# A graph layer on one core: more of adj's first block begun while h is still being made

## The diff under test

Nine of the twenty rounded groups of h are made by VectorE and not by ScalarE; there are four h stages and not two; and h's products and turned features use other PSUM banks, so that the three banks of d_ps are free for adj. During h, ScalarE issues ten quarters of the first four pieces one at a time, from group 4 on; VectorE turns five parts of adj (at groups 17, 19, 25, 26, 27); ScalarE rounds three of them (at 21, 28, 29) and GpSimd subtracts one, after its fourteenth remainder of h. TensorE does ten and six spare transposes at the start, and a spare activation loads ScalarE's table there. The features are still issued by SyncE in the same order. In block 0 ScalarE issues later loads behind its rounding and not ahead of it.

```diff
-EARLY = (26, 28)
-FIRST_LOADS = (12, 17, 21, 25)
+EARLY = (17, 19, 25, 26, 27)
+EARLY_LEFT = 18
+EARLY_HIGHS = (21, 28, 29)
+EARLY_LOW = 13
+FIRST_LOADS = {4: ((0, 0),), 6: ((0, 2),), 8: ((0, 1),), 10: ((0, 3),), 13: ((1, 2),), 16: ((1, 3),), 19: ((2, 2),), 22: ((2, 3),),
+               25: ((3, 2),), 28: ((3, 3),)}
+ROUND_BY_DVE = 9
+STAGES = 4
+WARM = (10, 6)
...
-        h_stage = [t[:, 0:PART, :] for t in xy]
+        h_stage = [stages[:, s, :, :] for s in range(STAGES)]
...
-        featT_ps = [d_ps[:, 2 * ROWS:3 * ROWS], small_ps[:, :]]
-        h_ps = [d_ps[:, s * ROWS:(s + 1) * ROWS] for s in range(2)]
+        featT_ps = [y_ps[:, :], small_ps[:, :]]
+        h_ps = [t[:, :] for t in acc]
...
+        def wait_h_high(eng, count):
+            eng.wait_ge(h_high_by_dve, min(count, ROUND_BY_DVE))
+            if count > ROUND_BY_DVE:
+                eng.wait_ge(h_high_by_act, count - ROUND_BY_DVE)
...
-                    load_piece(sp, k, row, rows, (0, 1))
+                    load_piece(sp, k, row, rows, [q for q in range(NQ) if q not in BY_ACT[k]] if is_first(n) and k < RAWS else (0, 1))
                     if k == X_LOAD:
-                        if isinstance(n, int) and n < 2:
-                            sp.wait_ge(h_low_done, NS)
...
             for i in range(NS):
-                pool.wait_ge(h_high_done, i + 1)
-                nc.gpsimd.tensor_tensor(h_low[:, i, :, :], h_stage[i % 2], h_high[:, i, :, :].bitcast(FP32),
+                wait_h_high(pool, i + 1)
+                nc.gpsimd.tensor_tensor(h_low[:, i, :, :], h_stage[i % STAGES], h_high[:, i, :, :].bitcast(FP32),
                                         ALU.subtract).then_inc(h_low_done, 1)
+                if i == EARLY_LOW:
+                    low_part(ON_POOL[0], ROWS, 0)
...
+            def warm(count):
+                for i in range(count):
+                    nc.tensor.transpose(d_ps[:, (i % 2) * P:(i % 2 + 1) * P], ident[:, :], ident[:, :])
+            warm(WARM[0])
             pe.wait_ge(w_loaded, 32)
             for w in range(2):
                 last = nc.tensor.transpose(wT_ps[:, w * P:(w + 1) * P], w_nat[:, w, :], ident[:, :])
             last.then_inc(wT_done, 1)
+            warm(WARM[1])
...
-                        pe.wait_ge(h_biased, ENDS[k])
+                        pe.wait_ge(h_biased, max(ENDS[k], NP - 1))
                         ready = sum(q < ENDS[k] for q in SPLIT)
-                        pe.wait_ge(h_high_done, ready)
+                        wait_h_high(pe, ready)
                         pe.wait_ge(h_low_done, ready)
...
+            act.wait_ge(eps_set, 1)
+            nc.scalar.activation(std[:, 0:1], eps[:, 0:1], ACT.Copy)
...
             for g in range(NP):
                 copy_featT(g)
-                if g >= 2 and g - 2 in SPLIT:
+                if g >= 2 and g - 2 in SPLIT[ROUND_BY_DVE:]:
                     split_h(SPLIT.index(g - 2))
                 if g == 6:
...
-                for k, at in enumerate(FIRST_LOADS):
-                    if g == at:
-                        load_piece(act, k, 0, ROWS, (2, 3))
+                for k, q in FIRST_LOADS.get(g, ()):
+                    load_piece(act, k, 0, ROWS, (q,))
+                if g in EARLY_HIGHS:
+                    act.wait_ge(turned, SPLIT[EARLY_HIGHS.index(g)] + 1)
+                    high_part(EARLY_HIGHS.index(g), ROWS, 0)
...
+                    if last_of_piece and not is_first(n):
+                        load_next(k, row, rows, n)
+                    if is_first(n) and s == HIGHS - 1:
+                        act.wait_ge(h_low_done, NS)
+                    if not (is_first(n) and s < len(EARLY_HIGHS)):
+                        high_part(s, rows, n)
...
-                    wait(dve, h_low_done, i - 1)
-                    dst = h_stage[i % 2]
+                    wait(dve, h_low_done, i - STAGES + 1)
+                    dst = h_stage[i % STAGES]
...
+                if g in SPLIT[:ROUND_BY_DVE]:
+                    dve.wait_ge(h_biased, g + 1)
+                    nc.vector.tensor_copy(h_high[:, i, :, :], dst).then_inc(h_high_by_dve, 1)
...
-                    if is_first(n) and SPLIT.index(p) == ON_DVE[0]:
-                        dve.wait_ge(h_biased, NP)
...
-                    if not (is_first(n) and p < ENDS[0]):
+                    if not (is_first(n) and p < len(EARLY)):
```

More of the change, by code:

```diff
@@ L98, in gnn_layer @@
     assert sum(nb for _, _, nb in PIECES) == SECTIONS * WIDTH and max(LOW_AFTER) < NP
+    BY_ACT = [[] for _ in range(RAWS)]
+    for loads in FIRST_LOADS.values():
+        for k, q in loads:
+            BY_ACT[k].append(q)
     ctx = ExitStack()
@@ L117, in gnn_layer @@
         raw = [sb(f"raw{s}", [P, G, PIECE * Q]) for s in range(RAWS)]
-        high = [sb(f"high{s}", [P, PART, G, Q], FP32R) for s in range(HIGHS)]
+        base = -(-nc.sbuf_base // 32) * 32
+        high = [sb(f"high{HIGHS - 1}", [P, PART, G, Q], FP32R)]
+        high = [sb(f"high{s}", [P, PART, G, Q], FP32R) for s in range(HIGHS - 1)] + high
+        stages = nc.alloc_sbuf_tensor_at("stages", [P, STAGES, PART, P], FP32, offset=base)
+        assert STAGES * P <= G * Q
         h_high = sb("h_high", [P, NS, PART, P], FP32R)
@@ L148, in gnn_layer @@
         left_turn = xT_ps[2 * Q:3 * Q, :].rearrange("p (g i) -> p g i", g=G)
-        FEAT_SLOT = 2
         TILE = G * Q
         slots_flat = adjT[:, :, :, :].rearrange("p b g i -> p (b g i)")
-        FEAT_AT = [FEAT_SLOT * PART * TILE + s * WIDTH * P for s in range(SECTIONS + 1)]
+        FEAT_AT = [SLOTS * PART * TILE - (SECTIONS - s) * WIDTH * P for s in range(SECTIONS + 1)]
         feat = [slots_flat[:, FEAT_AT[s]:FEAT_AT[s + 1]].rearrange("p (b f) -> p b f", f=P) for s in range(SECTIONS)]
         featT = [t[:, 0:PART * P].rearrange("p (b f) -> p b f", f=P) for t in (xT, actT)]
-        featT_ps = [d_ps[:, 2 * ROWS:3 * ROWS], small_ps[:, :]]
-        h_ps = [d_ps[:, s * ROWS:(s + 1) * ROWS] for s in range(2)]
+        featT_ps = [y_ps[:, :], small_ps[:, :]]
+        h_ps = [t[:, :] for t in acc]
         wT_ps = xT_ps[:, 0:2 * P]
-        featT_left_ps = y_ps[:, 0:P]
-        h_left_ps = y_ps[:, P:2 * P]
+        featT_left_ps = xT_ps[:, 2 * P:3 * P]
+        h_left_ps = xT_ps[:, 3 * P:4 * P]
+        assert PART * TILE + 5 * P <= FEAT_AT[0]
         staging = slots_flat[:, PART * TILE:PART * TILE + 5 * P]
@@ L190, in gnn_layer @@
         h_biased = sem("h_biased")
-        h_high_done = sem("h_high_done")
+        h_high_by_dve = sem("h_high_by_dve")
+        h_high_by_act = sem("h_high_by_act")
         h_low_done = sem("h_low_done")
@@ L310, in _, with low_part @@
             nc.gpsimd.memset(raw[0][0:Q, :, 0:Q - LEFT], 0.0).then_inc(ahead_zeroed, 1)
+            def low_part(s, rows, n):
+                g = rows // Q
+                lo, hi = place(SPLIT[s])
+                pool.wait_ge(high_done, n * NS + s + 1)
+                nc.gpsimd.tensor_tensor(lows[:, lo:hi, 0:g, :], adjT[:, lo:hi, 0:g, :],
+                                        high[s % HIGHS][:, :, 0:g, :].bitcast(FP32), ALU.subtract).then_inc(low_by_pool, 1)
             for i in range(NS):
-                pool.wait_ge(h_high_done, i + 1)
-                nc.gpsimd.tensor_tensor(h_low[:, i, :, :], h_stage[i % 2], h_high[:, i, :, :].bitcast(FP32),
+                wait_h_high(pool, i + 1)
+                nc.gpsimd.tensor_tensor(h_low[:, i, :, :], h_stage[i % STAGES], h_high[:, i, :, :].bitcast(FP32),
                                         ALU.subtract).then_inc(h_low_done, 1)
+                if i == EARLY_LOW:
+                    low_part(ON_POOL[0], ROWS, 0)
             def low_parts(row, rows, n, par):
-                g = rows // Q
                 for s in ON_POOL:
[L320 to L323, removed]
+                    if not (is_first(n) and s == ON_POOL[0]):
+                        low_part(s, rows, n)
             over_blocks(pool, low_parts)
@@ L452, in split_h, with high_part @@
                 act.wait_ge(h_biased, SPLIT[i] + 1)
-                nc.scalar.activation(h_high[:, i, :, :], h_stage[i % 2], ACT.Copy).then_inc(h_high_done, 1)
+                nc.scalar.activation(h_high[:, i, :, :], h_stage[i % STAGES], ACT.Copy).then_inc(h_high_by_act, 1)
+            def high_part(s, rows, n):
+                g = rows // Q
+                p = SPLIT[s]
+                source = d_turn[:, :, 0:g, :] if PARTS[p][1] == "D" else adjT[:, place(p)[0]:place(p)[1], 0:g, :]
+                wait_high(act, n, s)
+                nc.scalar.activation(high[s % HIGHS][:, :, 0:g, :], source, ACT.Copy).then_inc(high_done, 1)
             for g in range(NP):
                 copy_featT(g)
-                if g >= 2 and g - 2 in SPLIT:
+                if g >= 2 and g - 2 in SPLIT[ROUND_BY_DVE:]:
                     split_h(SPLIT.index(g - 2))
@@ L470, in _ @@
                     split_h(SPLIT.index(g))
-            act.wait_ge(eps_set, 1)
             act.wait_ge(b_loaded, 32)
```

(18 more changed lines are left out.)

## The computation

```
h   = item_feat @ W_item.T + b_item          # 10000 x 128
b   = x @ W_user.T + b_user
y   = x + relu(adj @ h + b)                  # adj is 10000 x 10000
out = (y - mean(y)) / sqrt(var(y) + 1e-5)    # over the 128 features of each row
```

## The kernel as it stood

| | before |
|---|---|
| time, median of three runs | 1216.76 us (1216.14 to 1217.9) |
| time of the profiled execution | 1216.14 us |
| its span | 1214.2 us |
| TensorE busy | 1189.9 us (98%) |
| GpSimd busy | 1108.2 us (91%) |
| VectorE busy | 1080.0 us (89%) |
| ScalarE busy | 672.8 us (55%) |
| DMA, mean over the span | 343 GB/s |

### Profiler output for the unedited kernel

One profiled execution on the slowest core, in us unless ns is written; L12 is line 12 of the kernel. 1 busy time (PEld: TensorE's weight loads), 2 busy tenths in 40 slices (PEclk: granted clock), 3 DMA queues, 4 the chain that ended last, 5 costly groups with the idle time before them and its releaser, 6 DMA issues.

```text
span 1214.2 us, 17415 instructions
## 1 busy us (share of the span) xinstructions
PE 1189.9 (98%) x4779; PEld 857.7 (71%) x4779; DVE 1080.0 (89%) x994; ACT 672.8 (55%) x635; POOL 1108.2 (91%) x348
## 2 busy tenths in 40 slices
PE   8899999999999999999999999999999999999996
PEld 7566767676767676767777776767676777776786
DVE  3889989898989898989899898989898989898974
ACT  5554655555555555555555656565555556565643
POOL 4789999999999999999999989898989999999995
PEclk9999999999999999999999999999999999999999
DMA  8999999999999999999999999999999999999983
GB/s 210 346 360 354 361 354 364 351 361 358 356 358 354 356 362 356 354 353 368 350 357 352 366 352 358 348 370 342 369 345 361 350 363 352 359 354 355 351 233 102
DMA packets 513206, 416.61 MB, mean 343 GB/s; under 512 B 16992, under 2 KB 508176, under 8 KB 513180
## 3 DMA queue, kind: packets, MB, share of 16 engines
q1 hardware_dynamic: 261636, 210.92, 54.3%
q10 hardware_dynamic: 251544, 205.37, 51.7%
HBM read 411.10 MB, written 5.12 MB: 343 GB/s over the span
## 4 chain that ended last, share of the span: by engine, by line
PE 52%; POOL 26%; issue 13%; DVE 3%; SPq 2%; ACT 1%; ACTq 1%; DMA 1%; POOLq 0%; DVEq 0%
PE acc L388 50%; POOL lows L322 26%; DVE adjT L587 2%; SPq L271 2%; ACTq L279 1%; DMA raw<-in_adj_dram 1%; ACT high L532 1%; PE acc L424 1%; PE y_ps L380 0%; PE xT_ps L371 0%; SPq L279 0%; PE acc L425 0%; DVE lows L593 0%; ACT xy L497 0%; DVE stats L617 0%
## 5 line engine op out<-in xcount | busy, mean ns | idle before, releaser
L322 POOL TENSOR_TENSOR lows<-adjT,high 128x1536 fp32r<-128x1536 f32 (+1 forms) x320 | 1086.9, 3435 | 72.8 <-ACT high L532 72.7
L587 DVE STREAM_TRANSPOSE adjT<-raw 128x1536 f32<-128x1536 f32 (+3 forms) x520 | 737.8, 1465 | 1.0 <-DMA raw<-in_adj_dram 0.3
L532 ACT ACTIVATE high<-adjT 128x1536 fp32r<-128x1536 f32 (+1 forms) x320 | 462.9, 1459 | 469.4 <-issue 187.6
L388 PE MATMUL acc<-high,h_high 128*128 128x512 f32 (+1 forms) x1200 | 544.3, 455 | 1.6 <-ACT high L532 1.6
L388 PE MATMUL acc<-high,h_low 128*128 128x512 f32 (+1 forms) x1200 | 463.5, 387 | 0.0
L388 PE MATMUL acc<-lows,h_high 128*128 128x512 f32 (+1 forms) x1200 | 336.9, 389 | 6.2 <-POOL lows L322 5.8
L388 PE MATMUL acc<-adjT,h_full 128*128 128x512 f32 (+1 forms) x720 | 335.6, 584 | 0.0
L388 PEld LDWEIGHTS acc<-high,h_high 128*128 128x128 f32 x1200 | 226.0, 188 | 88.1 <-issue 43.7
L388 PEld LDWEIGHTS acc<-high,h_low 128*128 128x128 f32 x1200 | 226.2, 189 | 84.5 <-issue 45.5
L388 PEld LDWEIGHTS acc<-lows,h_high 128*128 128x128 f32 x1200 | 221.3, 188 | 61.6 <-POOL lows L322 16.5
L388 PEld LDWEIGHTS acc<-adjT,h_full 128*128 128x128 f32 x720 | 134.3, 190 | 91.1 <-issue 76.3
(11 more groups left out here) (51 smaller groups left out, 245.1 us busy)
## 6 DMA issues: line engine op xcount, KB each, us to landing
raw<-in_adj_dram ACTq DMA_DIRECT2D x228, 448.0 KB, 9.1
raw<-in_adj_dram SPq DMA_DIRECT2D x228, 448.0 KB, 8.8
raw<-in_adj_dram ACTq DMA_DIRECT2D x228, 384.0 KB, 9.3
raw<-in_adj_dram SPq DMA_DIRECT2D x209, 384.0 KB, 9.3
raw<-in_adj_dram SPq DMA_DIRECT2D x19, 416.0 KB, 8.3
xy<-in_x_dram SPq DMA_DIRECT2D x19, 256.0 KB, 8.0
out_dram<-xy ACTq DMA_DIRECT2D x19, 256.0 KB, 8.5
raw<-in_adj_dram SPq DMA_DIRECT2D x12, 252.0 KB, 5.0
```

What stands on the lines that cost most here:

```text
L322: nc.gpsimd.tensor_tensor(lows[:, lo:hi, 0:g, :], adjT[:, lo:hi, 0:g, :], high[s % HIGHS][:, :, 0:g, :].bitcast(FP32), ALU.subtract).then_ ...
L388: return nc.tensor.matmul(total, weights, moving[:, 0:g, :].rearrange("p g i -> p (g i)"), start=first, stop=final)
L532: nc.scalar.activation(high[s % HIGHS][:, :, 0:g, :], source, ACT.Copy).then_inc(high_done, 1)
L587: nc.vector.transpose(dst, raw[k % RAWS][:, 0:g, at + lo * Q:at + hi * Q].rearrange("p g (b i) -> p b g i", i=Q)).then_inc(turned, 1)
```

## Forecast, written ahead of the run

The prediction took TensorE as the bound from about 80 us, with gains only in the first block: 1216.8 - 5 (idle) - 1 (clock) + 1.5 (longer h) = 1212.3 us, range 1208.5 to 1216.5 us.

## On the chip

Run time went up by 0.63%.

The changed kernel took 1224.53 us (median of four runs, 1224.26 to 1226.26) against 1217.29 us (four runs) of the kernel before: the ratio is 1.0063, with a 95% interval of 1.0047 to 1.0079. It is slower by 0.6%, and the forecast was faster. Its profiled execution took 1224.78 us, with a span of 1222.7 us, 8.5 us over the 1214.2 us of before.

A forecast was written before the change was run, and what follows sets the result against it.

The forecast's parts named there:

- From about 80 us on TensorE sets the time: Whole kernel after the ramp: TensorE always busy, every block costs the same, so a first-block gain carries unchanged to the end.
- A filled assembly line: Start of the product, 40 to 80 us: parts of adj prepared during h remove 5 of 5.8 us TensorE idle.
- 1 us of lower clock: First block: besides the idle time, 1 us lost to TensorE's lower granted clock (0.91 from 40 us) would go.
- h would be 1.5 us longer: During h: three more turns and one rounding, some 7 us of work, partly in slack; product begins near 41.3 us.
- The 2 us that the stages, the moved rounding and the warm start were to give back: During h: stages, ScalarE work moved away and warm start return perhaps 2 us, within the net 1.5 us delay.
- The way to the other side: Early adj quarters from group 4 delay features and h by 7 us, giving 1219.3 us; slower by over 0.2%: 0.06.

## Afterwards

### Why the prediction was wrong

The change was forecast to take the kernel from 1216.8 to 1212.3 us; it took 1224.5 us against 1217.3. By the runs the main cause of the measured loss is the supply of adj in the first 60 us: the DMA moved 28.3 MB in the first 100 us in place of 31.1, which at the 356 GB/s of the late stage is 7.9 us, and the span grew by 8.5 us. With only that supply slowed in the kernel before, and h and the start of the product as they were (39.37 us), the time was 1230.8 us against 1217.9, so the supply alone can set the end. No run gave the changed kernel its supply back and kept all else, so the supply's share in that kernel rests on these bytes and on five other variants, in which the missing bytes told the longer span within 2 us.

**From about 80 us on TensorE sets the time, and what the first block wins or loses is carried.** Right in the main. TensorE is busy for the whole of the window from 1000 to 1100 us in both traces, and the lag of the changed kernel was 6.6 us in block 0, 7.4 near 1050 us and 8.4 in the last block. But "from about 80 us on" is too early: with adj's loads and early work put back, the kernel was 1.0 us ahead at 101 us and 1.7 us behind at 220 us.

**A filled assembly line would remove 5 of the 5.8 us that TensorE idles between 40 and 80 us, and 1 us of lower clock.** This is the step that failed. It took the empty assembly line for the limit of the first block, because the waits named GpSimd and ScalarE. From the first matmul of the product to 80 us TensorE did idle only 1.4 us in place of 5.8, 4.4 us less, but the product began 9.86 us later, so the idle time had moved ahead of the product; over the whole stretch from 40 to 80 us it was 5.9 us, as before. And the filled line isn't needed for it: with two parts turned and none rounded or subtracted ahead, as in the kernel before, and the product beginning at 42.60 us, it idled 2.4 us. With the change's loads, two parts turned, one rounded and one subtracted, and the product beginning at 43.53 us, it idled 3.6. Parts made ahead are worth little when the pieces behind them come later. A row that could have warned stood in the page: from 60 to 100 us the DMA moves 361 GB/s, at times 376, against the 356 of the late stage, which fits a first block that is catching up on its data. VectorE's own waits for adj, 1.8 us from 40 to 80 us, did not show it.

**The clock.** The 1 us of lower clock did not come back either: the granted clock was 0.91 in the window from 40 us before and 0.78 after, at 0.88 from 50 us where it had been 0.92, and the first six matmuls of the product took 4.19 us where they took 2.74. TensorE had idled for 4.43 us ahead of h's last groups, and from 46 to 52 us the granted clock was 0.50, the lower level of 1.2 GHz. The figures between 0.50 and 1.00 are means of the two levels in one window. The spare transposes lie at the start, where the granted clock was 1.00 before and after, so they have no part in this.

**h would be 1.5 us longer, by the turns' own durations.** The term of the sum that was furthest off: the product began 9.86 us later. The sum counted the engines' work and not their waits. Two waits made it: TensorE waited 4.9 us for features, and VectorE's third turn of adj, placed after group 25 of h, needed piece 1, whose lower half SyncE issues behind all features. It waited 3.89 us with the bias of h behind it, and TensorE 4.43 us. With the turns of piece 1 and two roundings moved back behind h the product began at 43.53 us and the time was 1222.0 us: they cost 6.1 us of the start, but 2.6 us of the time. The 2 us that the stages, the moved rounding and the warm start were to give back did not show: with them kept and adj's loads and early work put back, the product began at 42.60 us, 2.8 us later than in the kernel before, behind a wait of 2.42 us for adj.

**The way to the other side: quarters of adj delay the features by 7 us, 1219.3 us.** The mechanism was right as far as it went. SyncE was done with the features 7.2 us later. With the early quarters as the only addition to a kernel that has the rest of the change, but none of adj's early work, the ratio to the kernel before rose from 1.0011 to 1.0031. What it lacked was the second half: I priced the six quarters at 376 GB/s and thought of them as bytes moved ahead of time. In loads measured by themselves, features alone went at 227 GB/s and features with adj together at 230. The change moved 0.33 MB more from 10 to 25 us, and from 25 to 40 us the DMA moved 238 GB/s in place of 318: features were still under way, where in the kernel before two streams of adj ran alone from about 30 us on.

**What was not thought of: the rate of adj itself.** From 49 to 57 us the DMA was full and moved 208 GB/s. ScalarE had issued nothing from 41.2 to 50.5 us, since it stood behind the blocked h, and what it issued then had hardly moved by 56 us: from 49 to 56 us SyncE's queue moved 1.42 MB and ScalarE's 0.02 MB, so nearly all that moved went to quarters 0 and 1, which are SyncE's. Why ScalarE's transfers had to wait for over 5 us is open; in the kernel before, too, transfers that it issued from 41.60 us on moved only from about 46 us, and its queue was nearly still from 44 us. Measured by themselves, loads to quarters 0 and 1 go at 207 GB/s from two queues as from one, and to quarters 0 and 2 at 361. While only one half of the partitions is written, adj therefore goes at some two fifths less, and the DMA engines look full. That also fits the attempt to let ScalarE load all of piece 1: it put two queues on the lower half (209 GB/s from 40 to 45 us) and took 1227.1 us.

How the 7 us divide is known roughly, in shares of the time before. The rest of the change, with adj's loads and early work put back, came out at 1.0011 (interval 1.0001 to 1.0022); the early quarters add about 0.2%; the earlier turns of piece 0, one rounding and the early subtraction add 0.05%, within the noise; the turns behind piece 1 and the roundings with them add 0.27%. The intervals of neighbouring steps touch, so none of these shares is exact. A late 0.9 us of the changed kernel, lost between 1104 and 1163 us, stays open; three of the other variants lose the same 1 us there, and it is part of the 0.6 to 1.9 us by which the spans are longer than the missing bytes explain.

### What to carry to other kernels

Before moving a load ahead, look at what it will run beside: if the DMA engines are already near full, it moves little ahead and pushes back what is first in need. By the rates here (207 against 361 GB/s) a load of 32 partitions should have one in the other half of SBUF beside it; no run tried the changed kernel with its loads arranged so. In an engine with a fixed program order, work for the next stage belongs ahead of this stage's steps only if its data has landed by then in the trace, with room: one turn that waits can stop the other engines of the stage and the loads that they would issue. A head start is worth something only if the scarcest supply has it too, so compare the bytes delivered by the end of the ramp and not the moment at which the product begins.

### What the runs showed of the hardware

- Loads of 448 KB to 32 partitions: 207 GB/s from one queue, 204 from two queues to the same quarter, 207 from two to quarters 0 and 1, 361 to quarters 0 and 2, 356 to 0, 1 against 2, 3. A busy share of 1.12 stands beside 207 GB/s and one of 1.09 beside 361, so the share of busy DMA engines doesn't tell which of the two rates holds.
- Rows of features, 512 bytes, moved at 227 GB/s alone and at 226 GB/s when they had piled up (DMA share 1.14). Mixed with adj, in rows of 768 to 896 bytes, all together moved 230 GB/s, and the features got 0.29 MB of 0.92 MB.
- Once ScalarE's earlier loads were done, its next ones moved late: those issued at 41.60 us in the kernel before from about 46 us on, those issued at 50.51 us in the changed one from about 56 us on, while SyncE's queue moved about 205 GB/s.
- With adj's loads and early work put back and the rest of the change kept, h waited for adj: the first turn of adj inside it waited 2.42 us for its piece, and the DMA moved 204 GB/s from 44 to 50 us behind that.
